# A ViT tower on one core: fewer warm-up matmuls, another load order, and small operations moved between engines

### What was edited?

- `WARM` goes from 10 to 7, and one warm-up matmul (`WARM1`) is added between the transposes of LN1's weights and `turn(0)`.
- `load_W(0, 1)` moves behind `load_x(1, 1)`, and `load_W(1, 1)` behind the last pixels.
- The blocks of `F` are made by ACT, four copies behind its root of LN1.
- `posb` + LN2's bias moves from POOL to DVE, in front of `center(0)`.
- For groups 2 to 5 the correction rides along as a 193rd column of `take`, whose weight there is 1, and POOL's `root2` adds it to mean and variance itself before the power; so it waits for `h_free` and not for `var2`. `take(g)` gets a wait for `var2`.
- The sum of the two roots in `normed` becomes a third ACT instruction in `roots3`.
- `take(3)` and `take(5)` move ahead of `tokens(2)` and `tokens(4)`.
- On TensorE all of `product(0)` but groups 4 and 5 stands ahead of `turn(1)`, and `product(1, [4, 5])` moves from behind `turn(3)` to behind `turn_Win()`.
- `apply4(1)` moves from ahead of `multiply(5)` to between its first and second operation.

```diff
-    WARM, WARM2 = 10, 2
+    WARM, WARM1, WARM2 = 7, 1, 2
...
             load_x(1, 0)
+            load_x(1, 1)
             load_W(0, 1)
-            load_x(1, 1)
-            load_W(1, 1)
             load_x(2, 0)
             load_x(2, 1)
+            load_W(1, 1)
...
-            pool.wait_ge(l_pos, 32)
-            pool.wait_ge(l_ln2, 32)
-            g_.tensor_tensor(posb[0:CLS, :], posb[0:CLS, :], ln2b_bc[:, :], ADD).then_inc(posb_ready, 1)
...
             def root2(g):
                 n = ROWS[g]
-                pool.wait_ge(var2, g + 1)
+                pool.wait_ge(h_free, g + 1)
+                k = step(g_.tensor_scalar(ve2[0:n, g:g + 1], h_area[0:n, g, D:D + 1], ag2[0:n, g, 0:1],
+                                          ag2[0:n, g, 1:2], ADD, ADD))
+                pool.wait_ge(pool_step, k)
...
+            act.wait_ge(tab_ready, 1)
+            for b in range(3):
+                copy(F[:, 0:6 * S].rearrange("p (s b f) -> p s b f", s=2, b=3)[:, :, b], tb_n[:, :, :],
+                     scale=blk[:, b:b + 1]).then_inc(F_ready, 1)
+            copy(F[:, FC - 1:FC], ident[:, CLS:CLS + 1]).then_inc(F_ready, 1)
+
             act.wait_ge(F_ready, 4)
...
                 a_.activation(s3[0:n, g, 1:2], ag3[0:n, g, 1:2], ACT.Sqrt).then_inc(rs3_ready, 1)
+                act.wait_ge(rs3_ready, 3 * g + 2)
+                copy(s3[0:n, g, 1:2], s3[0:n, g, 0:1], scale=EPS6, bias=s3[0:n, g, 1:2]).then_inc(rs3_ready, 1)
...
-            dve.wait_ge(tab_ready, 1)
-            for b in range(3):
-                v.tensor_tensor(F[:, 0:6 * S].rearrange("p (s b f) -> p s b f", s=2, b=3)[:, :, b], tb_n[:, :, :],
-                                blk[:, b:b + 1].unsqueeze(2).broadcast_to([128, 2, S]), MUL).then_inc(F_ready, 1)
-            v.tensor_scalar(F[:, FC - 1:FC], ident[:, CLS:CLS + 1], 1.0, None, MUL).then_inc(F_ready, 1)
...
+            dve.wait_ge(l_pos, 32)
+            dve.wait_ge(l_ln2, 32)
+            v.tensor_tensor(posb[0:CLS, :], posb[0:CLS, :], ln2b_bc[:, :], ADD).then_inc(posb_ready, 1)
+
             def center(g):
...
-                k = step(v.bn_aggr(ag2[0:n, g, :], st2[0:n, g, :]))
-                dve.wait_ge(vec_step, k)
-                v.tensor_tensor(ve2[0:n, g:g + 1], hbank(g)[:, D:D + 1], ag2[0:n, g, 1:2], ADD).then_inc(var2, 1)
+                ins = v.bn_aggr(ag2[0:n, g, :], st2[0:n, g, :])
+                if g < 2:
+                    k = step(ins)
+                    dve.wait_ge(vec_step, k)
+                    ins = v.tensor_tensor(ve2[0:n, g:g + 1], hbank(g)[:, D:D + 1], ag2[0:n, g, 1:2], ADD)
+                ins.then_inc(var2, 1)
...
-                v.scalar_tensor_tensor(h[0:n, g, :], hbank(g)[:, 0:D], ag2[0:n, g, 0:1], ln2w_bc[0:n, :],
+                c = D if g < 2 else D + 1
+                dve.wait_ge(var2, g + 1)
+                v.scalar_tensor_tensor(h_area[0:n, g, 0:c], hbank(g)[:, 0:c], ag2[0:n, g, 0:1], ln2w_bc[0:n, 0:c],
                                        SUB, MUL).then_inc(h_free, 1)
...
-                dve.wait_ge(rs3_ready, 2 * (g + 1))
-                k = step(v.scalar_tensor_tensor(s3[0:n, g, 1:2], s3[0:n, g, 0:1], EPS6, s3[0:n, g, 1:2], MUL, ADD))
-                dve.wait_ge(vec_step, k)
+                dve.wait_ge(rs3_ready, 3 * (g + 1))
                 v.reciprocal(s3[0:n, g, :], s3[0:n, g, :]).then_inc(rc_ready, 1)
...
             apply4(0)
-            apply4(1)
-            multiply(5)
+            multiply(5, lambda: apply4(1))
...
+            warm(WARM1)
             turn(0)
             warm(WARM2)
-            product(0, [0, 2])
+            product(0, [0, 2, 3, 1])
             turn(1)
-            product(0, [3, 1, 4, 5])
+            product(0, [4, 5])
...
             turn(3)
-            product(1, [4, 5])
             product(2, [0, 1])
...
             turn_Win()
+            product(1, [4, 5])
             product(2, [4, 5])
```

More of the change, by code:

```diff
@@ L169, in vit_tower_kernel @@
         ob = sb("ob", [CLS + 1, D])
-        ln2w_bc = sb("ln2w_bc", [CLS, D])
+        ln2w_bc = sb("ln2w_bc", [CLS, D + 1])
         ln2b_bc = sb("ln2b_bc", [CLS, D])
@@ L181, in vit_tower_kernel @@
         rs2 = sb("rs2", [128, NG])
-        h = sb("h", [CLS + 1, NG, D])
+        h_area = sb("h", [CLS + 1, NG, D + 1])
+        h = h_area[:, :, 0:D]
         h2 = sb("h2", [CLS + 1, NG, D])
@@ L372, in _ @@
             sp.dma_start(tokb[RW + 2:RW + ST:4, :], tok_b.partition_broadcast(NW)).then_inc(l_tokb, 16)
-            sp.dma_start(ln2w_bc[:, :], ln2_w.partition_broadcast(CLS)).then_inc(l_ln2, 16)
+            sp.dma_start(ln2w_bc[:, 0:D], ln2_w.partition_broadcast(CLS)).then_inc(l_ln2, 16)
             sp.dma_start(ln2b_bc[:, :], ln2_b.partition_broadcast(CLS)).then_inc(l_ln2, 16)
@@ L875, in _ @@
             v.memset(rs2[96:128, 0:1], 1.0).then_inc(pads_ready, 1)
+            step(v.memset(ln2w_bc[:, D:D + 1], 1.0))
             v.memset(ms1[:, :, 3], 1.0).then_inc(cols_ready, 1)
@@ L1047, in multiply @@
                 if between is not None:
-                    normed(between)
+                    between()
                 k = step(v.tensor_tensor(yb.rearrange("p e (s c) -> p e s c", s=2),
@@ L1092, in _ @@
             center(3)
+            take(3)
             tokens(2)
             spread(2)
-            take(3)
             tokens(3)
@@ L1104, in _ @@
             center(5)
+            take(5)
             tokens(4)
             spread(4)
-            take(5)
             tokens(5)
@@ L1110, in _ @@
             spread(5)
-            multiply(2, between=5)
+            multiply(2, lambda: normed(5))
             multiply(3)
```

### What does the profiler show before the change?

One profiled execution on the slowest core, in us unless ns is written; L12 is line 12 of the kernel. 1 busy time (PEld: TensorE's weight loads), 2 busy tenths in 40 slices (PEclk: granted clock), 3 DMA queues, 4 the chain that ended last, 5 costly groups with the idle time before them and its releaser, 6 DMA issues.

```text
span 92.0 us, 1866 instructions
## 1 busy us (share of the span) xinstructions
PE 84.7 (92%) x590; PEld 72.0 (78%) x590; DVE 59.6 (65%) x209; ACT 40.2 (44%) x107; POOL 41.7 (45%) x111
## 2 busy tenths in 40 slices
PE   5998998999999979999999959999999999999930
PEld 5987897879988858897889959977669329887820
DVE  4859999779999999899959695671000425058310
ACT  0639777502638473136913261628346007850000
POOL 6627799998888490205970508181202013000000
PEclk9999999999999999999999999999999999999999
DMA  0999999579752999479999995101022032000211
GB/s 7 221 250 250 252 238 245 105 156 217 211 181 59 302 325 217 132 98 280 218 223 319 327 327 168 63 8 48 17 57 65 5 92 62 0 0 0 76 46 41
DMA packets 16046, 13.59 MB, mean 148 GB/s; under 512 B 5399, under 2 KB 14340, under 8 KB 16036
## 3 DMA queue, kind: packets, MB, share of 16 engines
q1 hardware_dynamic: 15148, 13.39, 56.6%
q10 hardware_dynamic: 888, 0.08, 0.9%
HBM read 12.43 MB, written 1.04 MB: 146 GB/s over the span
## 4 chain that ended last, share of the span: by engine, by line
PE 51%; DVE 21%; POOL 7%; DMA 7%; issue 6%; SPq 4%; DVEq 0%
PE ps L1202 48%; DMA pixel_area<-in_x_dram 7%; DVE xT_area L1049 3%; POOL powr_area L542 2%; SPq L349 2%; DVE h L1011 2%; SPq L354 2%; POOL rs L597 2%; POOL line_area L516 2%; DVE xT_area L1044 2%; DVE st L984 2%; DVE st L1017 1%; DVE h L994 1%; DVE xs L1029 1%; DVE h L1067 1%
## 5 line engine op out<-in xcount | busy, mean ns | idle before, releaser
L1202 PE MATMUL ps<-W_area,xT_area 128*108 128x192 f32 (+2 forms) x72 | 13.6, 328 | 0.3 <-DVE xT_area L921 0.3
L1202 PEld LDWEIGHTS ps<-W_area,xT_area 128*108 128x108 f32 (+2 forms) x72 | 10.9, 170 | 0.9 <-issue 0.7
L1202 PE MATMUL ps<-W_sb,pixel_area 128*124 128x192 f32 x48 | 8.8, 332 | 0.0
L1202 PEld LDWEIGHTS ps<-W_sb,pixel_area 128*124 128x124 f32 x48 | 7.7, 187 | 1.2 <-issue 1.2
L1202 PE MATMUL ps<-WoutT,xT_area 128*108 128x192 f32 (+1 forms) x42 | 7.6, 328 | 0.5 <-DVE xT_area L1055 0.5
L652 POOL TENSOR_TENSOR W_area<-W_area,m0b_bc 124x192 f32<-124x192 f32 x4 | 2.4, 591 | 11.6 <-DMA W_area<-h_scratch 11.6
L1202 PEld LDWEIGHTS ps<-WoutT,xT_area 128*108 128x108 f32 (+1 forms) x42 | 6.8, 177 | 0.9 <-DVE xT_area L1055 0.9
L1202 PE MATMUL ps<-dM,WinT 128*128 128x216 f32 (+2 forms) x36 | 7.2, 335 | 0.0
L659 ACT ACTIVATE xT_area<-ps 120x192 f32<-120x192 f32 (+2 forms) x6 | 2.6, 438 | 9.1 <-PE ps L1202 9.1
L1202 PEld LDWEIGHTS ps<-dM,WinT 128*128 128x128 f32 x36 | 5.8, 190 | 0.8 <-issue 0.8
L1202 PE MATMUL ps<-warm_sb 128*128 128x128 f32 x24 | 5.3, 405 | 1.1 <-DVE warm_sb L873 1.1
(11 more groups left out here) (216 smaller groups left out, 198.5 us busy)
## 6 DMA issues: line engine op xcount, KB each, us to landing
line_area<-in_L_ffn_A_W_dram SPq DMA_DIRECT2D x5, 576.0 KB, 9.3
A_sb<-in_L_ffn_A_W_dram SPq DMA_DIRECT2D x5, 384.0 KB, 4.2
pixel_area<-in_x_dram SPq DMA_DIRECT2D x6, 288.0 KB, 5.7
A1R<-in_L_ffn_A_W_dram SPq DMA_DIRECT2D x10, 96.0 KB, 3.8
W_sb<-in_L_ffn_moe_W_dram SPq DMA_DIRECT2D x1, 576.0 KB, 7.2
W_area<-in_L_tok_W_dram SPq DMA_DIRECT2D x2, 192.0 KB, 6.0
W_sb<-in_L_ffn_moe_W_dram SPq DMA_DIRECT2D x1, 384.0 KB, 6.3
W1R<-in_L_ffn_moe_W_dram SPq DMA_DIRECT2D x2, 192.0 KB, 5.9
```

The costliest lines, as they stand in the source:

```text
L1202: return t.matmul(out_, lhsT, rhs, start=start, stop=stop, skip_group_check=True)
```

### How fast was the old version?

| | us |
|---|---|
| runs of the kernel | 94.95, 94.01, 94.91: median 94.91 |
| the profiled execution | 93.76 |
| its span in the trace | 92.0 |

### What happened to the run time?

The kernel now needs 1.3% less time.

The changed kernel takes 92.66 us in the median of six runs (92.45 to 93.86), against 94.67 for the kernel before in the same session (93.86 to 98.47). The ratio is 0.9867, with a 95% interval from 0.9828 to 0.9906: faster by 1.3%. The ratio counts, of each kernel, the runs within 1.5% of its fastest; the kernel before has many longer ones, so its median lies further off than the ratio says. The profiled execution takes 92.72 around a span of 91.0, against 93.76 and 92.0: 1.04 less, where the prediction had 0.95.

A forecast was written before the change was run, and what follows sets the result against it. TensorE, busy 92% of the span, was taken as the bound, with two waits for DVE to shorten. Profiled: 93.76 - 0.25 - 0.7 = 92.8; median: 94.91 - 0.95 = 94.0, range 92.9 to 95.2.

The forecast's parts named there:

- The second term, -0.7: Back half: apply4(1) inside multiply(5) brings norm4(2) to 53.6 and cuts TensorE's 0.93 wait to 0.2, gaining 0.7 us.
- The low bound of 0.3: Back half: gain of only 0.3 if apply4(1)'s scaling collides again and two wide operations follow late.
- The first term, -0.25: TensorE's wait for multiply(0): project_out(0) starts at 33.89 instead of 34.14; bounds -0.51 and +0.13.
- This is the price of the reorder: TensorE behind the fold: product(1, [4, 5]) adds 0.64 against 0.48 won, so it reaches what follows 0.16 later.
- covered narrowly: root2's new round trip, gaps 0.9 in all, hidden by about 1.1 of DVE work between take(3) and tokens(3).
- sign of being wrong: DVE: a tokens that waits for POOL by more than 0.2 would show the prediction wrong.
- Worth: 0: Front: less warming saves 0.9 but earns nothing, since product(1) waits for put_xT(1) on ACT.
- Rival 2: TensorE's front: clock rises some 3 us later, product(0) costs 1.9 more; 93.2 profiled or 94.3 median; chance 0.13.
- 0.9 of cover: Front: the 0.9 saved by less warming absorbs a slower start of TensorE before product(1).
- forecast of 92.8: Profiled execution: 93.76 - 0.25 - 0.7 = 92.8, 1.0% less; chance 0.50.
- Rival 3: DVE until multiply(0): posb add misses POOL's gap or trips are uncovered, first term 0; 93.1 or 94.2; chance 0.08.
- Rival 4: TensorE's front: clock stays low, 1% slower if the upper level comes after about 12.6; chance 0.12.

The follow-up runs named there:

- experiment 1: Kernel before with only apply4(1) moved between the first and second operation of multiply(5): 94.74 us against 95.01, too few runs for a ratio.
- experiment 2: Changed kernel with apply4(1) put back ahead of multiply(5): 94.57 us, ratio 0.9958 to the kernel before.
- experiment 9: Kernel before with the four DVE operations for LN1's eps column moved to where POOL computes nothing: 94.07 us, ratio 1.0005 to the kernel before.
- 11: Kernel before with the eps column early and apply4(1) inside multiply(5): 93.37 us, ratio 0.9943 to the kernel before.
- experiment 7: Changed kernel with product(1, [4, 5]) back behind turn(3), ahead of product(2, [0, 1]): 94.03 us, ratio 0.9856 to the kernel before.
- experiment 3: Kernel before with only the new warming, load order and order of products: 94.35 us, ratio 1.0012 to the kernel before.
- experiment 5: Changed kernel with the old warming, ten matmuls and none ahead of turn(0): 93.75 us, ratio 0.9899 to the kernel before.
- experiment 12: Changed kernel with two groups of product(0) ahead of turn(1), as before, and the old warming: 93.04 us, ratio 0.9905 to the kernel before.
- experiment 10: Changed kernel with only two groups of product(0) ahead of turn(1), as before the change: 92.94 us, ratio 0.9921 to the kernel before.
- experiment 6: Changed kernel with the old order of loads: 94.10 us, ratio 1.0024 to the kernel before.
- 8: Changed kernel with two warm-up matmuls at the start instead of seven: 94.32 us, ratio 1.0037 to the kernel before.

### Why was the prediction right, and where it was not?

**The second term, -0.7, was right by its own steps.** `norm4(2)` was put at 53.6 and came at 53.24; with the 0.37 that the front had won added back it is 53.61. TensorE's wait was put at 0.2 and is 0.22. The low bound of 0.3, for a scaling that collides again, was too cautious: it took 0.64 again, and the term was whole. Experiments 1 and 2 show the wait go and come with this edit alone, 9 and 11 its worth: 0.70 in the traces and the medians, 0.6 by the ratios.

**The first term, -0.25, was too small by 0.12**, and its place was right. The chain ran as worked out, 0.12 to 0.29 earlier at each step: `turn(5)` 14.47 for 14.66, `fold` 18.12 for 18.31, `center(0)` 19.04 for 19.22, the reciprocal behind ACT's roots 25.46 for 25.75, the operation ahead of `multiply(0)` 31.21 for 31.33. The first 0.18 is the landing of the second pixels, 7.09 instead of 7.27, which no edit touches and which lies between 6.85 and 7.32 in the other profiled executions: this part of the gain is luck. "This is the price of the reorder": the 0.64 of `product(1, [4, 5])` ate the 0.67 won at `fold`, so that TensorE reached its rest of the transforms at 29.74, where 29.76 - 0.18 + 0.16 would be 29.74. But the price buys DVE's earlier start, and it falls where TensorE would wait for WinT's copy (experiment 7); the second of these the prediction did not see. ACT was what came late next, as said: DVE stood 0.47 in front of the reciprocal. Of the 0.29 by which DVE was early there, 0.12 is left at `multiply(0)`: `tokens(3)`, which the prediction called covered narrowly, waited 0.33 for POOL, more than the 0.2 that it had named as a sign of being wrong, and two more reciprocals waited for ACT. What was taken off DVE did not decide: with the front alone (experiment 3) the operation ahead of `multiply(0)` starts at 31.22, with the whole change at 31.21.

**"Worth: 0" for the warming held for the two profiles that were compared, and was argued too narrowly.** In both, `turn(5)` waits for POOL's last line-up (0.26 before, 0.19 after), so that what TensorE wins ahead of it ends there, and `product(1)` waits for ACT's copy, with 0.8 in the profile after, as was said. The argument leaves out that the four products ahead of `turn(1)` need the time that the shorter warming frees: with the old warming `fold` came 0.55 later in experiment 5, part of it from a `turn(0)` at the lower level. It also leaves out DVE, which in the kernel before stood idle for 1.0 until LN1's transposes had passed the warm-up; with the new warming it gets them at 5.23 instead of 6.22, and `product(0)` no longer depends on when the second pixels land (experiment 12). The times do not settle it: kernels 10 and 12 differ by 0.10, and the lowest run of kernel 5 is that of the changed kernel. What one of these edits is worth depends on whether the others are there.

**Rival 2, the clock, is not a case of its own kind; it is some of the executions.** The prediction gave it 0.13 and a loss of 0.4 against the forecast (93.2 against 92.8). In three of the seven profiles with less warming (2 and 6, and 8 with the least) the eight records of `product(0)` took 2.4 to 2.9 instead of 1.52, and `project_out(0)` came 0.90 to 1.36 later than in the changed kernel, of which in the sixth the old loads may have a part, and the collision of the add to `posb` has 0.16. The "0.9 of cover" was not there: `turn(1)` stands behind the slow records, ACT's copy waits for it, and `product(1)` for the copy. The Trainium skill, "TensorE: Matmul & The Clock Gate", Part 1, has the slow clock as the default that activity releases; the traces agree, and they add that the same instructions find it released by 5.5 us in one execution and at nearly 10 in another. That the profiled execution of the changed kernel had the early clock is luck that the forecast of 92.8 needed.

**Rival 3, the collision, is some of the executions too.** In the changed kernel's profile the add to `posb` came near the end of POOL's first sum, as the rival said (16.46 + 2.04 = 18.50; the add from 18.38 for 0.34), and so cost next to nothing. In experiment 5 it missed the gap, as the rival has it: it waited for the second sum, took 1.17, and `center(0)` started at 20.02 (the rival: near 20.2). In 2, 6 and 8 it took 0.74, 0.89 and 0.74, of which only the sixth lost something behind it, 0.16. An addition of 24 x 1 that the change does not touch was hit as well, and by how much depends on when DVE's statistics end and POOL's sums begin, both of which the change moves.

**Rival 4 did not come**: the latest that any of these profiles shows the slow records is 10.3 (experiment 6).

**The step from the profiled execution to the median failed.** The profiled execution was put at 92.8 and took 92.72. The median was put at 94.0, by taking the profile's difference off the median of before, and is 92.66, 1.3 lower and 0.24 under the low end of the range. The three runs shown of before (94.01 to 94.95) were taken for scatter around one time. In 29, 31 and 33 runs of three later sessions the kernel before lies between 93.0 and 98.9, with medians from 94.2 to 95.2, so that a part of its executions carries a loss that the profiled one did not have. The collisions of experiment 1 are one such loss seen in a trace, a lower granted clock goes with the longest runs, and which share is whose stays open (experiment 9). The changed kernel lost some of that too, and this was in no term of the sum. In part the 92.66 may be luck: five of six runs lie between 92.45 and 92.72 and one at 93.86, while kernels 2 and 7, with the same warming and loads, have only four and three of their twelve runs in a lower group (up to 93.57 and 92.94). The profiles from the lower groups have the early clock (changed kernel, 7), that of kernel 2, from its upper group, the late one. With more runs of the changed kernel its median may lie higher; that was not measured.

### What carries over to other kernels?

A warm-up in front of TensorE's first needed work is a delay for every engine that waits for that work, so its price is read at all of them and not at the next matmul alone; and what stands between it and the first long chain of other engines should be the shortest piece that releases them (`turn(1)` early: experiment 10 points that way, but was not run beside the changed kernel). Short DVE operations with two inputs in SBUF belong where POOL is idle: a 0.15 us addition can cost 1.4 in an execution that meets the wrong instruction, though taking it away left the median where it was (experiment 9). A scaling that waits for another engine goes between two long operations that don't, and this pays in full if what it held up is the end of TensorE's wait.

### What did the runs show that was not expected?

- The DVE addition of 24 x 1 took 0.15, 0.62, 1.42 and 1.45 us in four kernels, and in the two longest it ended within 0.02 of POOL's sum of 2.04: it waited for the end of that one instruction, whatever its own size. In the changed kernel, too, it ended with an operation of POOL (at 16.39). The three table steps did the same beside a POOL copy with one input (1.27 and 1.34 instead of 0.77).
- With the same 14 + 2 warm-up records at the start, TensorE's upper clock (2.4 GHz) was there by `turn(0)`, at 5.45, in the changed kernel's profile and only at the end of `product(0)` in that of experiment 2: 1.52 and 2.69 for the same eight records, while the granted clock of the whole span reads 0.995 and 0.994. The lengths of the records tell the two apart, the granted clock does not.
